# Six-block decoder kernel: first transfers split, rotation on one engine, new order of calls

**Trace summary.** How to read it: one execution, slowest core, us unless ns; L and a number is a source line. 1 busy time by engine, 2 the same in 40 slices (tenths; PEclk the granted TensorE clock), 3 DMA queues, 4 the chain that set the end, 5 groups by cost and what they waited for, 6 DMA issues and landing times.

```text
span 171.4 us, 3085 instructions; the slowest of 8 cores (170.4 to 171.4 us)
## 1 busy us (share of the span) xinstructions
PE 156.5 (91%) x1130; PEld 120.8 (70%) x1130; DVE 108.0 (63%) x278; ACT 66.1 (39%) x168; POOL 35.6 (21%) x44
## 2 busy tenths in 40 slices
PE   0499999999999999999899899999999999999970
PEld 0358896676687565788549787686878888888960
DVE  0037958776887899579999579786454232222652
ACT  2100473352243575754311476722336415223131
POOL 7215940000002100048530104951100000000000
PEclk9999999999999999999999999999999999999997
DMA  3999999970000000000000000000000000000001
GB/s 64 253 314 339 344 320 376 318 273 8 0 4 0 0 4 0 0 4 2 0 0 4 0 0 0 0 0 4 0 0 2 0 4 2 0 0 4 0 20 41
DMA packets 2766, 11.59 MB, mean 68 GB/s; under 512 B 224, under 2 KB 1248, under 8 KB 2112
## 3 DMA queue, kind: packets, MB, share of 16 engines
q1 hardware_dynamic: 2752, 11.40, 20.5%
HBM read 11.13 MB, written 0.26 MB: 67 GB/s over the span
## 4 chain that ended last, share of the span: by engine, by line
PE 64%; DVE 16%; issue 5%; DMA 5%; ACT 4%; POOL 3%; SPq 1%; DVEq 0%; POOLq 0%; ACTq 0%
PE bank L526 12%; PE bank L544 8%; PE bank L336 7%; PE bank L442 5%; DVE ln_r L798 5%; DMA pack_attn_mix<-in_attn_mix 5%; PE bank L390 4%; PE bank L552 4%; DVE experts L832 4%; PE bank L349 3%; PE bank L362 3%; PE bank L533 3%; POOL attn_room L1129 2%; PE bank L503 1%; PE bank L261 1%
## 5 line engine op out<-in xcount | busy, mean ns | idle before, releaser
L526 PE MATMUL bank<-xT,trees 128*128 128x256 f32 x96 | 27.4, 383 | 0.0
L871 DVE TENSOR_SCALAR experts<-bank,pack_scan 128x256 f32<-128x256 f32 x24 | 11.4, 481 | 23.4 <-PE bank L533 23.3
L1151 POOL TENSOR_TENSOR experts<-experts,pt 128x512 f32<-128x512 f32 x14 | 17.6, 1271 | 32.4 <-DVE experts L832 32.2
L1065 ACT ACTIVATE experts<-bank,pack_scan 128x256 f32<-128x256 f32 x24 | 11.4, 474 | 25.0 <-PE bank L533 23.2
L832 DVE TENSOR_TENSOR_SCAN experts<-experts,bank 128x512 f32<-128x512 f32 x16 | 18.9, 1203 | 1.9 <-PE bank L463 1.4
L526 PEld LDWEIGHTS bank<-xT,trees 128*128 128x128 f32 x96 | 16.4, 190 | 3.2 <-issue 0.8
L544 PE MATMUL bank<-experts,trees 128*128 128x256 f32 x64 | 18.3, 380 | 0.0
L336 PE MATMUL bank<-kblk,qrow 128*128 128x512 f32 x32 | 16.5, 602 | 0.0
L442 PE MATMUL bank<-pt,adecs 128*128 128x256 f32 x64 | 15.8, 384 | 0.3 <-DVE pt L815 0.3
L978 ACT ACTIVATE pt<-bank 128x512 f32<-128x512 f32 x16 | 9.5, 597 | 14.6 <-PE bank L349 14.4
L732 DVE TENSOR_REDUCE mx<-bank 128x4 f32<-128x512 f32 x16 | 11.0, 687 | 4.6 <-PE bank L336 4.5
(11 more groups left out here) (182 smaller groups left out, 269.1 us busy)
## 6 DMA issues: line engine op xcount, KB each, us to landing
experts<-in_experts SPq DMA_DIRECT2D x2, 2048.0 KB, 18.4
trees<-in_trees SPq DMA_DIRECT2D x1, 3072.0 KB, 31.8
pack_bits<-in_bits SPq DMA_DIRECT2D x1, 864.0 KB, 24.2
pack_heads<-in_heads SPq DMA_DIRECT2D x1, 643.5 KB, 9.7
pack_attn_mix<-in_attn_mix SPq DMA_DIRECT2D x1, 640.0 KB, 7.7
pack_mlp<-in_mlp SPq DMA_DIRECT2D x1, 521.0 KB, 10.5
pack_scan<-in_scan SPq DMA_DIRECT2D x1, 333.5 KB, 21.0
xin<-in_x SPq DMA_DIRECT2D x2, 128.0 KB, 3.7
```

Of the source, the lines that this page charges most:

```text
L526: m = MM(P[h][k % 2][:, 0:T], fw1[:, f, c, :], xT[h][:], start=True, stop=False)
L871: V.tensor_scalar(hid[h][k % 4], P[h][k % 2][:, 0:T], fb1[:, k:k + 1], 0.0, ALU.add, ALU.max)._wait_ge(hid_ps[h], k + 1).then_inc(hid_dve[ ...
L1065: A(hid[h][k % 4], P[h][k % 2][:, 0:T], ACT.Relu, bias=fb1[:, k:k + 1])._wait_ge(hid_ps[h], k + 1).then_inc(hid_act[h], 1)
L1151: Q.tensor_tensor(by_seq(hs[h][u % STATES], T), by_seq(hs[h][u % STATES], T), bc[h][:, T:2 * T].unsqueeze(1).to_broadcast([128, 2, T]), AL ...
```

**Old kernel.**

| what | value |
| --- | --- |
| time, median of 3 runs | 172.82 us |
| the profiled execution's own time | 172.96 us |
| its span on the slowest core | 171.4 us |
| spans of the eight cores | 170.4 to 171.4 us |
| granted TensorE clock, mean of a core | 0.993 to 0.997 |
| PE busy | 156.5 us (91%) |
| DVE busy | 108.0 us (63%) |
| ACT busy | 66.1 us (39%) |
| POOL busy | 35.6 us (21%) |
| read from HBM | 11.13 MB |
| the chain that ended last, by engine | PE 64%, DVE 16%, issue 5%, DMA 5%, ACT 4%, POOL 3% |

**Reference program.**

```python
# block 1: linear attention (no softmax), 16 heads of 8, rotation of pairs by position
q = rope((x @ Wq + bq).reshape(b, l, 16, 8)); k = rope((x @ Wk + bk).reshape(b, l, 16, 8)); v = x @ Wv + bv
# rope: cos and sin have shape (l, 4): the same for every head
out_r = xr * c - xi * s;  out_i = xr * s + xi * c
score = einsum('bhlm', q, k) / sqrt(8);  y = (score @ v) @ Wo + bo
x = layernorm(x + y)
# block 2: 16-head softmax attention over ctx (96 wide), then relu MLP without residual; layernorm
# block 3: 8 experts, two linear layers each (no activation), top-2 gates by softmax; layernorm
# block 4: a state space scan over the 128 positions, 16 states; layernorm
# block 5: one-head softmax attention over ctx; layernorm
# block 6: three routed trees (16 leaves of 64) give q, k, v; softmax attention; layernorm
```

**Patch.**

- The pack of x's first weights is loaded as two transfers (identity, then Wq/Wk/Wv), each with its own semaphore. Of the pack with biases and rotation tables, 400 columns with the biases and one period (8 columns) of each table come as one transfer, and head mask, Wo and bo as another; the rest of the tables is no longer loaded.
- Both products of the rotation are on VectorE and read one period of 8 columns, repeated for all heads. GpSimd keeps the addition of bo.
- `warm_up` (11 products) and the loading of a function by a first activation are gone. Calls of `fill` go from 28 to 26, in other places.
- Some semaphores that counted one event are merged into neighbours.
- The lists of calls of all engines are in a new order. Near the end both halves' last `att_out` stand next to each other.

```diff
-    "attn_mix": [("bqkv", 3 * D), ("cos", 2 * D), ("sin", 2 * D), ("headmask", D), ("wo", D), ("bo", D)],
+    "attn_mix": [("cos", 2 * D), ("bqkv", 3 * D), ("sin", 2 * D), ("headmask", D), ("wo", D), ("bo", D)],
...
+        biases_at, mix_at = 2 * D - HD, 7 * D
+        cos, sin = (packs["attn_mix"][:, at:at + HD] for at in (biases_at, 5 * D))
...
-            sp.dma_start(by_seq(xin[0][:]), ...).then_inc(x_in[0], 16)
-            sp.dma_start(packs["attn_in"][:], t["attn_in"]).then_inc(pack_in["attn_in"], 16)
-            sp.dma_start(by_seq(xin[1][:]), ...).then_inc(x_in[1], 16)
-            sp.dma_start(packs["attn_mix"][:], t["attn_mix"]).then_inc(pack_in["attn_mix"], 16)
+            load_x(0)
+            sp.dma_start(ident, t["attn_in"][:, 0:128]).then_inc(ident_in, 16)
+            sp.dma_start(wqkv, t["attn_in"][:, 128:]).then_inc(pack_in["attn_in"], 16)
+            load_mix(slice(biases_at, 5 * D + HD), rope_in)
+            load_x(1)
+            load_mix(slice(mix_at, None), pack_in["attn_mix"])
...
-            turn(0, 0); turn(1, 0); fill(0, 1, 0); fill(0, 1, 0); attn0_qkv(0); attn0_qkv(1); warm_up()
-            fill(0, 0, 0); fill(0, 0, 0); attn0_kv(0); attn0_mix(0); ctx_hk(0); ctx_hv(0); attn0_out(0); ctx_ak(0)
-            ctx_av(0); attn0_kv(1); ctx_mk(0); attn0_mix(1); ctx_hk(1); ctx_hv(1); turn(0, 1); attn0_out(1)
+            turn(0, 0); fill(0, 1, 0); fill(0, 1, 0); fill(0, 1, 0); fill(0, 1, 0); fill(0, 1, 0); attn0_qkv(0)
+            turn(1, 0); fill(0, 0, 0); attn0_qkv(1); attn0_kv(0); fill(0, 1, 0); attn0_mix(0); ctx_hk(0); ctx_hv(0)
+            ctx_ak(0); attn0_out(0); attn0_kv(1); ctx_av(0); attn0_mix(1); ctx_hk(1); ctx_hv(1); ctx_mk(0)
...
-            att_turn(1, 1); fill(0, 0, 0); att_out(1, 1)
+            tree_mask(1, 22); tree_mask(1, 23); att_turn(1, 1); tree_leaves(1, 21); tree_leaves(1, 22)
+            tree_leaves(1, 23); att_out(0, 1); att_out(1, 1)
...
+            def attn0_cos(h):
+                every = cos.unsqueeze(1).unsqueeze(1).to_broadcast([128, G, 2 * D // HD, HD])
+                V.tensor_tensor(periods(rot[h]), periods(qkv[h][:, :, 0:2 * D]), every, ALU.mult)._wait_ge(attn0_dve[h], DV_QKV + G)
+
+            def attn0_sin(h):
...
+                for i in range(2):
+                    every = ps[:, :, i].unsqueeze(1).unsqueeze(1).to_broadcast([128, G, 2 * D // HD, HD // 2])
+                    last = V.tensor_tensor(po[:, :, :, :, i], pair[:, :, :, :, 1 - i], every, ALU.mult)
...
-            warm_zero(); attn0_bias(0, 0); attn0_bias(0, 1); attn0_sin(0); attn0_rot(0); attn0_bias(1, 0)
-            attn0_bias(1, 1); attn0_mask(0); attn0_sin(1); attn0_rot(1); ctx_values(0); attn0_sum(0); prep_biases()
+            attn0_bias(0, 0); attn0_bias(0, 1); attn0_cos(0); attn0_sin(0); attn0_rot(0); attn0_bias(1, 0)
+            attn0_bias(1, 1); attn0_mask(0); attn0_cos(1); attn0_sin(1); attn0_rot(1); ctx_values(0); attn0_mask(1)
...
-            tree_relu(1, 23); tree_values(1); att_inv(1, 1); normalize(0, 5); att_sum(1, 1); ln_stats(1, 5)
-            ln_aggr(1); normalize(1, 5)
+            att_inv(0, 1); tree_values(1); att_inv(1, 1); att_sum(0, 1); ln_stats(0, 5); att_sum(1, 1); ln_aggr(0)
+            ln_stats(1, 5); ln_aggr(1); normalize(0, 5); normalize(1, 5)
...
-            def attn0_cos(h):
+            def attn0_res(h):
                 pool.wait_ge(pack_in["attn_mix"], 16)
-                Q.tensor_tensor(rot[h], qkv[h][:, :, 0:2 * D], each(cos), ALU.mult)._wait_ge(attn0_dve[h], DV_QKV + G).then_inc(rope_cos[h], 1)
+                pool.wait_ge(attn0_dve[1], DV_ROT)
-            attn0_cos(0); attn0_cos(1); attn0_res(1); attn0_res(0); ctx_blocks(0); ctx_blocks(1); heads_res(0)
+            attn0_res(0); attn0_res(1); ctx_blocks(0); heads_res(0); ctx_blocks(1); heads_res(1); zero_starts()
```

More of the change, by code:

```diff
@@ L212, in decoder @@
         CS_HK, CS_AK, CS_AV, CS_MK = 1, 2, 3, 4
-        SP_Z, SP_U, SP_BC = 1, 2, 3
+        SP_Z, SP_U, SP_BC, SP_IC = 1, 2, 3, 4
         SD_LANE, SD_AREP = 1, 2
@@ L242, in _ @@
             TURN_BANK = (0, 2, 0, 0, 1, 1)
[L244 to L248, removed]
             def fill(h, i, at):
@@ L256, in turn @@
                 if w == 0:
-                    pe.wait_ge(pack_in["attn_in"], 16)
+                    pe.wait_ge(ident_in, 16)
                     pe.wait_ge(x_in[h], 16)
@@ L267, in attn0_qkv @@
             def attn0_qkv(h):
+                pe.wait_ge(pack_in["attn_in"], 16)
                 for b in range(G):
@@ L433, in ssm_inp @@
                 pe.wait_ge(scan_dve, SD_AREP)
-                MM(P[h][1][:, 0:T], arep[:], dtu[h], start=True, stop=True)._wait_ge(dtu_ready[h], 1).then_inc(inp_ps[h], 1)
+                MM(P[h][1][:, 0:T], arep[:], dtu[h], start=True, stop=True)._wait_ge(dtu_ready[h], 1).then_inc(ssm_ps[h], 1)
             def ssm_rates(h, u):
@@ new lines, in _ @@
+            ctx_ak(0); attn0_out(0); attn0_kv(1); ctx_av(0); attn0_mix(1); ctx_hk(1); ctx_hv(1); ctx_mk(0)
+            attn0_out(1); turn(0, 1); ctx_ak(1); ctx_av(1); heads_q(0); fold_expert(0, 0); fold_expert(0, 1)
+            scores(0, 0); scores(0, 1); fold_expert(0, 2); scores_turn(0, 0); turn(1, 1); scores(0, 2)
+            scores(0, 3); heads_q(1); scores_turn(0, 1); fold_expert(0, 3); scores_turn(0, 2); scores(0, 4)
+            scores_turn(0, 3); ctx_mk(1); scores(0, 5); scores_turn(0, 4); scores(0, 6); values(0, 0); scores(0, 7)
@@ new lines, in _ @@
+            scores_turn(0, 5); scores(1, 0); scores_turn(0, 6); scores(1, 1); scores_turn(0, 7); scores(1, 2)
+            values(0, 1); scores_turn(1, 0); fold_expert(1, 0); fold_expert(1, 1); mlp_in(0); fold_expert(1, 2)
+            mlp_out(0); scores_turn(1, 1); scores(1, 3); fold_scan(); fold_expert(1, 3); scores(1, 4); turn(0, 2)
+            scores(1, 5); fold_step(); moe_logits(0); scores_turn(1, 2); moe_experts(0, 0); moe_experts(0, 1)
+            moe_experts(0, 2); scores_turn(1, 3); moe_experts(0, 3); values(1, 0); scores_turn(1, 4); scores(1, 6)
@@ new lines, in _ @@
+            scores_turn(1, 5); scores(1, 7); scores_turn(1, 6); turn(0, 3); fill(0, 1, 0); scores_turn(1, 7)
+            ssm_in(0); values(1, 1); ssm_inp(0); ssm_rates(0, 0); ssm_rates(0, 1); mlp_in(1); ssm_rates(0, 2)
+            ssm_rates(0, 3); mlp_out(1); ssm_rates(0, 4); ssm_rates(0, 5); ssm_rates(0, 6); ssm_gather(0, 0)
+            turn(1, 2); ssm_rates(0, 7); fill(1, 1, 128); fill(1, 1, 128); fill(1, 1, 128); moe_logits(1)
+            moe_experts(1, 0); moe_experts(1, 1); ssm_gather(0, 1); fill(0, 0, 0); fill(0, 0, 0); ssm_turn(0)
@@ new lines, in _ @@
+            moe_experts(1, 2); moe_experts(1, 3); fill(0, 1, 0); fill(0, 1, 0); fill(0, 1, 0); fill(0, 1, 0)
+            fill(0, 1, 0); fill(0, 1, 0); fill(0, 1, 0); fill(0, 1, 0); turn(0, 4); fill(0, 0, 0); fill(0, 0, 0)
+            att_scores(0, 0); fill(0, 0, 0); fill(0, 0, 0); fill(0, 0, 0); turn(1, 3); att_turn(0, 0); ssm_in(1)
+            att_out(0, 0); ssm_rates(1, 0); ssm_inp(1); ssm_rates(1, 1); ssm_rates(1, 2); turn(0, 5)
+            ssm_rates(1, 3); tree_nodes(0); tree_hidden(0, 0); tree_hidden(0, 1); ssm_rates(1, 4); tree_mask(0, 0)
@@ new lines, in _ @@
+            tree_sel(0); tree_mask(0, 1); ssm_rates(1, 5); tree_leaves(0, 0); tree_hidden(0, 2); tree_mask(0, 2)
+            tree_hidden(0, 3); tree_mask(0, 3); ssm_gather(1, 0); ssm_rates(1, 6); ssm_rates(1, 7)
+            tree_leaves(0, 1); tree_leaves(0, 2); tree_hidden(0, 4); tree_mask(0, 4); tree_hidden(0, 5)
+            tree_mask(0, 5); tree_leaves(0, 3); tree_leaves(0, 4); tree_hidden(0, 6); ssm_gather(1, 1)
+            tree_mask(0, 6); tree_hidden(0, 7); tree_mask(0, 7); tree_leaves(0, 5); ssm_turn(1); tree_hidden(0, 8)
@@ new lines, in _ @@
+            tree_mask(0, 8); tree_hidden(0, 9); tree_leaves(0, 6); tree_hidden(0, 10); tree_leaves(0, 7)
+            tree_mask(0, 9); tree_mask(0, 10); turn(1, 4); tree_leaves(0, 8); tree_hidden(0, 11); tree_mask(0, 11)
+            att_scores(1, 0); tree_leaves(0, 9); tree_leaves(0, 10); tree_hidden(0, 12); tree_mask(0, 12)
+            att_turn(1, 0); tree_hidden(0, 13); tree_mask(0, 13); tree_hidden(0, 14); tree_mask(0, 14)
+            att_out(1, 0); tree_leaves(0, 11); tree_hidden(0, 15); tree_mask(0, 15); tree_leaves(0, 12)
@@ new lines, in _ @@
+            tree_leaves(0, 13); tree_leaves(0, 14); tree_leaves(0, 15); tree_hidden(0, 17); turn(1, 5)
+            tree_hidden(0, 16); tree_mask(0, 16); tree_mask(0, 17); tree_nodes(1); tree_hidden(1, 0)
+            tree_hidden(1, 1); tree_mask(1, 0); tree_sel(1); tree_leaves(0, 16); tree_leaves(0, 17)
+            tree_mask(1, 1); tree_leaves(1, 0); tree_hidden(1, 2); tree_mask(1, 2); tree_hidden(1, 3)
+            tree_mask(1, 3); tree_hidden(0, 18); tree_mask(0, 18); tree_leaves(1, 1); tree_leaves(1, 2)
@@ new lines, in _ @@
+            tree_hidden(1, 4); tree_mask(1, 4); tree_hidden(1, 5); tree_mask(1, 5); tree_hidden(0, 19)
```

(90 more changed lines are left out.)

153 lines of the change are left out of this document (25 added, 128 removed).

**Predicted.** TensorE was taken as the bound. About 2.3 us gained at the front, less about 0.5 us at the end, gave net 1.8 us (172.8 to 171.0); 0.5 us for smaller waits made 170.5 us, range 168.0 to 173.0 us.

**Effect.** New time over old: 0.9901, so faster.

The changed kernel takes 171.22 us (median of 6 runs) against 172.82 us in front of the change. The ratio, changed to before, is 0.9901 with a 95% interval of 0.9884 to 0.9917: about 1.7 us, or 1%, faster. Ratios leave out executions in which some core ran at a lower granted clock than the others: the kernel before had one such core, at 0.985 and with a span of 173.9 to 174.6 us instead of about 171, in 9 of 19 further executions (175.5 to 176.2 us for the kernel, which lifts some of its medians), and the changed kernel in none of its six.

What follows compares the result with a forecast made beforehand.

Steps and rivals of the forecast that it cites:

- TensorE's queue is the bound: Whole kernel: TensorE hardly idles after the first block; what counts is its queue's early filling and the end's addition.
- The small transfer lands about 1.8 us earlier: Start: with 400 of 1280 columns and second-half x behind it, the table transfer lands about 1.8 us earlier than 7.72 us.
- the biases would then wait for the projections: Start: the first biases wait for the projections instead of the transfer; five fills ahead delay those projections.
- Cosine and sine together no more than 1.8 us on VectorE: Rotation at the start: on VectorE alone, without GpSimd beside it, both products cost no more than 1.8 us.
- The front sum, 2.3 us at attn0_kv(0): Start: transfer, rotation and dropped zero products together bring attn0_kv(0) and all behind it about 2.3 us earlier.
- In the middle the shift should pass through: Between front and end: the earlier start carries on, and nothing more is counted there.
- the 0.5 us added for waits closed by the new order: No stated place: smaller waits closed by the new order gain 0.5 us more, from 171.0 to 170.5 us.
- Five fewer fills between 80 and 100 us bring nothing: Middle, 80 to 100 us: five fewer fills free TensorE but not VectorE, so no gain is counted.
- The end costs 0.5 us: End: both halves' sums and statistics together add 0.62 and 0.50 us on VectorE, less overlap: about 0.5 us.
- The strongest way to the other side: Start: early products stay slow without zero products, stretching projections and first attention 4 to 6 us; about 176 us.

**Why the prediction was right in direction and too high in the size of the gain.**

The change gained 1.7 us (172.82 to 171.22 us, ratio 0.9901) where 2.3 us were forecast. The main cause of the gain: TensorE's first k-v products, from which on its queue is nearly full for the rest of the run, start 3.30 us earlier on the mean core (15.59 to 12.30 us) and 2.80 us on the slowest, because everything that had to come ahead of them was shortened together. The main cause of the shortfall: right behind them 1.06 us are given back, 0.62 us of it because VectorE's normalization has to wait for a GpSimd instruction that the new order puts beside it.

In the two traces the 3.30 us divide so, as means of the cores: 1.02 us because the first projections start earlier, 0.61 us because they need less time (2.36 instead of 2.98 us from their first record to the second bias, as fewer records run at the slow rate), 0.55 us from the rotation without GpSimd beside it, and 1.12 us because no unused products follow it. The 1.02 us come from two edits that no run separates: the identity is a transfer of its own, and the second half's turn, which on four cores of the old kernel waited 0.53 to 1.25 us for x of the second half, no longer stands ahead of the projections; three more fills work against them.

The conjunction is what counts. Leaving out the products of zeros alone in the old kernel gave 0.1% (172.65 us), putting as many unused products back in the new one took 1.9 us (173.31 us), and putting biases and tables back into one transfer took 2.2 us (173.41 us), a part of it through a fall of TensorE's granted clock.

The prediction, point by point:

- TensorE's queue is the bound, and what counts is how early it is full: right. PE stays at 20.00 of 20 us between 40 and 60 us and from 120 to 160 us in both traces, and at 19.75 and 20.00 us between 100 and 120 us.
- The small transfer lands about 1.8 us earlier: too low. It took 4.7 us instead of 7.72 us from nearly the same issue, 3.0 us earlier. That the biases would then wait for the projections was right for the late cores (9.58 us on the slowest). But the second bias, on which the rotation waits, had waited for the projections in the old kernel too, 2.96 to 3.05 us behind their start on all eight cores. So the transfer stood at the head of the chain of waits without setting the pace there, and its earlier landing pays only because the projections now start earlier: with one transfer again, the k-v products came 0.71 us later.
- Cosine and sine together no more than 1.8 us on VectorE: right, 1.45 us. With the cosine put back on GpSimd the sine products grew from 0.76 to 1.86 us. By the Trainium skill, page "SBUF — State Buffer", section "Who interferes with whom", a VectorE instruction with two SBUF inputs contends with a GpSimd instruction that reads SBUF; the trace agrees with that, 0.76 us alone and 1.86 us beside GpSimd.
- The front sum, 2.3 us at attn0_kv(0): the mechanism was right and the size too low, 2.80 us on the slowest core. The missing part is the start: the first projections begin 1.02 us earlier on the mean core and 0.74 us on the slowest, which the prediction did not count; it named only the fills that delay them.
- "In the middle the shift should pass through" together with the 0.5 us added for waits closed by the new order: this is the step that failed. Right behind the front, between the query projection and the first scores, 1.06 us were given back. In the new order of VectorE the second half's normalization stands ahead of the query rows, and there it meets GpSimd's spreading of the second half's keys, which now starts just before it: VectorE stood for 0.87 us until GpSimd's 1.90 us were over. With that GpSimd call moved behind the next one, and nothing else, the kernel took 170.59 us. That this is close to the predicted 170.5 us is partly luck, since other terms were off in both directions. The 0.5 us for waits closed by the new order had no row behind them, and no run shows them as a term of their own. The same section of the Trainium skill has a tensor_scalar that enters a two-port mode fully blocked until a running GpSimd instruction is over; the trace agrees, with the end at 23.36 us and the next start at 23.37 us, but no run here shows which mode the instruction ran in. Of the 1.06 us, 0.48 us came back up to mlp_in(0), a stretch in which TensorE's calls stand in a new order (no run isolates that); at ssm_turn(0) the shift was 2.73 us and at the last output product 2.47 us.
- Five fewer fills between 80 and 100 us bring nothing: right, PE busy 18.48 and 18.35 us, DVE 17.22 and 17.30 us, which fits the prediction's reading that VectorE sets the pace there; no run tests it.
- The end costs 0.5 us: too high. From the start of the last output product to the end of the span it was 5.87 us before and 6.03 us after (means), 0.2 us. In the chain of waits the two halves' sums and statistics take turns on VectorE from 163.5 us on.
- What the prediction had no term for: it read one core, the slowest. The old start made all cores wait for later transfers, which kept them within 1.0 us; the new one lets each core go as soon as its identity has landed (3.8 to 5.5 us) and its products have become fast (7.1 to 10.9 us), and the first k-v products are 2.36 us apart. The mean core gained 2.3 us, the slowest 1.8 us. The difference is an observation in the traces; no run was made that changes the spread alone.
- The strongest way to the other side, products that stay slow without the zeros: it did not occur in the changed kernel. The products became fast at about 7 to 11 us, while before it was 11 to 13 us. But it was nearer than it looked. With biases and tables in one transfer, TensorE waited up to 2.25 us without the zeros, and on two cores of the profiled execution the granted clock fell (to 0.50 in one of the stretches), which made them 1.6 and 3.1 us later; in nine of ten executions the slowest core had a mean clock of 0.983 or less. In the changed kernel the early transfer keeps the wait at 0.53 us or less, and no core fell.

**What to carry to other kernels.**

When several chains meet at the point where the bounding engine's queue becomes full, shortening one alone can give nothing (0.1% here for the products of zeros), and undoing one can give back all (the same products, 1.9 us) or a part (the cosine on GpSimd, 0.5 us); sum the terms along the new longest chain, not the parts of the change. An item at the head of a chain of waits need not set the pace: look whether idle time stands right behind it, and what ended that. After moving calls, look again at which GpSimd instruction now runs beside which VectorE instruction, for a collision of 1 us can sit right behind a gain of 3 us. And read the spread of the cores beside the slowest one: a start that waits for less starts less evenly.

**What the runs showed of the hardware that was not expected.**

- The granted clock fell within the first 15 us on cores whose products had become fast early (7.0 to 7.6 us) and that then waited about 2 us: 0.59, 0.50 and 0.77 in the three stretches of 3 us after a wait of 2.02 us, and 0.72 and 0.71 after one of 1.86 us. A core with a wait of 2.01 us, whose products had become fast later (9.5 us), showed no fall. Which of the two decides was not isolated.
- When the products become fast differs from core to core in one execution of one kernel: 7.1 us on core 7 and 10.9 us on core 6 after the change, though their first products started at 3.87 and 4.69 us.
- The loss of the normalize pair beside GpSimd's spreading was an exact wait: on all eight cores its second instruction began within 0.01 us of GpSimd's end.
- TensorE's first products run at half the later rate (records of the identity product 0.21 us apart instead of 0.11 us), while the granted clock of those stretches reads 1.00.
